# Query transposes ahead of the output projection, and query rotation ahead of a remainder, in the attention of a macaron layer

## The chip, the cores and the metric

The kernel runs on one core of a Trainium2 chip. The time is the device time of one launch, in microseconds (us), from three runs. The core has TensorE (PE, with its weight loads listed apart as PEld), VectorE (DVE), ScalarE (ACT), GpSimd (POOL), and a queue of DMA issues (SP). Each takes its own instructions in order, and they meet at semaphores.

## The reference

Input is `x` of shape (4, 512, 512) in fp32. Three sublayers follow each other, each on a layer norm of `x`:

```python
x = x + 0.5 * ffn(layernorm(x))      # dense 512x512 plus a gated sum of 4 low-rank (r=8) terms
x = x + attention(layernorm(x))      # 32 heads, latent key/value of 64, rotary part of 64
x = x + 0.5 * ffn(layernorm(x))      # the same weights as the first
# attention, for each head h:
c_q = xn @ w_q_down                                   # 192 wide
q   = [ (c_q @ w_q_up_nope_h) @ w_uk_h , rope(c_q @ w_q_up_rope_h) ]   # 64 + 64
k   = [ c_kv , rope(xn @ w_k_rope) ]                  # 64 + 64, shared by the heads
o_h = softmax(causal(q k^T / sqrt(192))) @ c_kv       # 512 x 64
y   = sum_h (o_h @ w_uv_h^T) @ w_out_h
```

## The kernel before

The weights are folded once: `w_uk` into the query projection (`wq1`, `wq2`), `w_uv` into the output (`wo`). Matmul operands are split into a rounded part (`_hi`) and its remainder (`_lo`), and a product is three matmuls: hi by hi, hi by lo, lo by hi. The batch of four is a loop; per batch element the attention (`attend`) goes over 16 pairs of heads, and then come the feed-forward steps.

One pair takes 5 slots (k = 0 to 4), in which the causal score tiles of its two heads are cut: widths 512, 512, 384+128, 384+128, 256+256 (`MEMBERS`). The order of the work is written out by hand as one function `work(g, u)` for each engine, u the slot in a body of 4 pairs; body 0 and body 3 are written out, bodies 1 and 2 are one loop. In slot u:

- PE computes the scores of slot u (L870 to L872), the queries of the next pair in k = 0 and k = 2 (`q_products`, L840, 10 matmuls, half of the rows each), the product with the values in k = 3 (`pv`, L906), the transposes of the probabilities of slot u-3 (L891, 4 of them), in k = 1 and k = 4 one of four row tiles of the output projection (`output`, L932, 6 matmuls of 512 columns), and in k = 1 and k = 3 the transposes of the query half (`q_transposes`, L852, 4 of them).
- DVE takes the row maxima (L1342), inverts row sums (L1297), subtracts for the remainders `qT_lo` (L1290) and `oT_lo` (L1351), does the rotary products of the query half (`q_rotary`, 4 instructions, L1279 and L1282), copies some transposed probabilities (L598) and adds the output to `x` (L1301).
- ACT does the exponentials (L1078), the other copies of transposed probabilities (L596), the plain part of the query half (`q_latent`, L1041), and the rounded parts `qT_hi` (L1047) and `oT_hi` (L1058).
- POOL adds the two rotary products (`halves`, L674, writes `q_tok`) and scales the probabilities (L701).

So a query half goes from PE (L840, PSUM bank `q_ps`) to DVE (`q_rotary`) and ACT (`q_latent`), from DVE to POOL (L674), and back to PE (L852), which waits for `q_tok_set` and `q_lat_set`; then ACT and DVE round it (L1047, L1290) for the scores of the next pair. `output` has only pairs 3 to 15 (and the tail) to run in, and the queries of the last pair are made in pair 14.

Of the kernel before, what the change touches and what calls it, by code (L numbers as in the profile page):

```python
# [103 lines left out]
def build(nc, hidden, w_q_down, w_q_up_nope, w_q_up_rope, w_kv_down, w_k_rope, w_uk, w_uv, w_out,  # L104
          W_base, b_base, lora_A, lora_B, router_W, router_b, domain_prior, active,
          rope_cos, rope_sin, out):
    with ExitStack() as ctx:
# [445 lines left out]
        def known(g, u, least):  # L553

            return not isinstance(g, int) or BODY * g + u >= least

        def within(g, u, most):

            return not isinstance(g, int) or BODY * g + u <= most
# [5 lines left out]
        def output_rows(u):  # L565

            p, k = u // UNITS, u % UNITS
            slots = OUT_SLOT if u < BODY else OUT_SLOT_TAIL
            return 2 * ((p + 1) % 2) + slots[k] if k in slots else None
# [33 lines left out]
        with nc.Block() as block:  # L603
# [111 lines left out]
            def _(pe):  # L715
# [127 lines left out]
                def q_transposes(b, n, half, opening):  # L843
                    m = 32 * b + 2 * n + half
                    pe.wait_ge(q_tok_set, m + 1)
                    pe.wait_ge(q_lat_set, m + 1)
                    if not opening:
                        pe.wait_ge(qT_hi_set, m)
                        pe.wait_ge(qT_lo_set, m)
                    for h in range(2):  # L850
                        for tt in range(2):
                            last = nc.tensor.transpose(qT_ps[:, (2 * h + tt) * P:(2 * h + tt + 1) * P],  # L852
                                                       q_tok[:, tt, h, :], ident[:])
                    last.then_inc(qT_done, 1)
# [20 lines left out]
                def bank_copies(b, g, v):  # L875

                    pair = 16 * b + BODY_PAIRS * g + v // UNITS
                    return 3 * pair + ACT_COPIES[v % UNITS], 2 * pair + DVE_COPIES[v % UNITS]

                def transpose_probs(b, g, v):  # L880
                    pe.wait_ge(prob_scaled, 80 * b + BODY * g + v + 1)
                    if known(g, v, 2):
                        by_act, by_dve = bank_copies(b, g, v - 2)
                        if (v - 2) % UNITS in ACT_BANKS:
                            pe.wait_ge(probT_by_act, by_act)
                        else:
                            pe.wait_ge(probT_by_dve, by_dve)
                    for h, i, c in MEMBERS[v % UNITS]:
                        for j in range(i + 1):
                            at = slice(c + j * P, c + (j + 1) * P)  # L890
                            last = nc.tensor.transpose(probT_ps[v % 2][:, at], prob[v % RING][:, at], ident[:])  # L891
                    last.then_inc(probT_done, 1)
# [58 lines left out]
                def attend(b):  # L951
                    def work(g, u):
                        k, p = u % UNITS, u // UNITS
                        if within(g, u, SLOTS - 1):
                            scores(b, g, u)
                        queries = within(g, u, UNITS * LAST_PAIR - 1)
                        n = BODY_PAIRS * g + p + 1
                        if k in (0, 2) and queries:
                            q_products(b, n, k // 2, False)
                        if k == PV_SLOT and known(g, u, UNITS):  # L960
                            pv(b, g, p - 1)
                        if known(g, u, T_LAG) and within(g, u, SLOTS - 1 + T_LAG):
                            transpose_probs(b, g, u - T_LAG)
                        if output_rows(u) is not None and known(g, u, 3 * UNITS):
                            output(b, g, p, output_rows(u))
                        if k in (1, 3) and queries:
                            q_transposes(b, n, k // 2, False)
                    attention((b, pe), work, TAIL)
                    last_outputs(b)

# [124 lines left out]
            def _(dve):  # L1095
# [174 lines left out]
                def q_rotary(b, n, half):  # L1270
                    m = 32 * b + 2 * n + half
                    dve.wait_ge(q_done, m + 1)
                    if not (isinstance(n, int) and n == 0 and half == 0):
                        dve.wait_ge(qT_done, m)
                    for tt in range(2):
                        t = 2 * half + tt
                        q = q_ps[:, tt * 256:(tt + 1) * 256].rearrange("p (h r) -> p h r", h=2)[:, :, KVL:HD] \
                            .rearrange("p h (k f) -> p h k f", k=2)
                        nc.vector.tensor_tensor(q_tok[:, tt, :, KVL:HD].rearrange("p h (k f) -> p h k f", k=2), q,  # L1279
                                                cos_sb[:, t, :].unsqueeze(1).unsqueeze(1).broadcast_to([P, 2, 2, HALF]),  # L1280
                                                ALU.mult)
                        last = nc.vector.tensor_tensor(q_sin[:, 2 * tt:2 * tt + 2, :, :], q,  # L1282
                                                       sin_sb[:, t, :, :].unsqueeze(1).broadcast_to([P, 2, 2, HALF]),
                                                       ALU.mult)
                    last.then_inc(q_rot_set, 1)

                def qT_low(b, n, half, par):
                    dve.wait_ge(qT_hi_set, 32 * b + 2 * n + half + 1)
                    at = slice(half * 256, (half + 1) * 256)
                    nc.vector.tensor_tensor(qT_lo[par][:, :, at], qT_ps.rearrange("p (h q) -> p h q", h=2),  # L1290
                                            f32(qT_hi[par][:, :, at]), ALU.subtract).then_inc(qT_lo_set, 1)
# [36 lines left out]
                def attend(b, more):  # L1328
                    def work(g, u):
                        k, p = u % UNITS, u // UNITS  # L1330
                        last_slot = first(BODIES - 1 - g) and u == BODY + TAIL - 1
                        if last_slot and more:
                            next_stats(b)
                        n1 = BODY_PAIRS * g + p + 1
                        queries = within(g, u, UNITS * LAST_PAIR - 1)
                        if within(g, u, SLOTS - 1):
                            dve.wait_ge(scores_ps, 80 * b + BODY * g + u + 1)
                            nc.vector.memset(wait_slots[:, u % RING:u % RING + 1], 0.0)
                            for m, (_, i, c) in enumerate(MEMBERS[k]):
                                w = (i + 1) * P  # L1340
                                bank = score_ps[u % 2][:, c:c + w]
                                last = nc.vector.tensor_tensor_reduce(bank, bank, mask[:, S - w:S], -1.0, HIGHEST,  # L1342
                                                                      ALU.add, ALU.min, neg_max[:, u % RING, m:m + 1])
                            last.then_inc(neg_max_set, 1)
                        if known(g, u, 1) and within(g, u, SLOTS):
                            inverse_sums(b, g, u - 1)
                        if k in (2, 4) and queries:
                            qT_low(b, n1, k // 2 - 1, (p + 1) % 2)
                        if k == 0 and known(g, u, 2 * UNITS):
                            dve.wait_ge(oT_hi_set, 16 * b + BODY_PAIRS * g + p - 1)  # L1350
                            nc.vector.tensor_tensor(oT_lo[oT_buffer(p - 2)][:], o_ps, f32(oT_hi[oT_buffer(p - 2)][:]),  # L1351
                                                    ALU.subtract).then_inc(oT_lo_set, 1)
                        if k in (0, 2) and queries:
                            q_rotary(b, n1, k // 2)
                        if last_slot and more:
                            row_moments(DOWN - 1).then_inc(var_set, 1)
                        v = u - T_LAG
                        if known(g, u, T_LAG) and within(g, u, SLOTS - 1 + T_LAG) and v % UNITS not in ACT_BANKS:
                            copy_probT(dve, nc.vector, b, g, v)
                        if output_rows(u) is not None and known(g, u, 3 * UNITS):  # L1360
                            add_output(b, output_group(g, p), output_rows(u))
                    attention((b, dve), work, TAIL)

                dve.wait_ge(mask_set, 1)
# [29 lines left out]
```

## Time and profile before

| | us |
|---|---|
| median of 3 runs (lowest, highest) | 1339.07 (1338.54, 1340.23) |
| the profiled execution's own time | 1338.54 |
| its span, first to last instruction | 1336.6 |
| PE busy | 1200.8 (90%) |
| DVE busy | 849.3 (64%) |
| ACT busy | 638.9 (48%) |
| POOL busy | 513.5 (38%) |
| mean granted TensorE clock, as a share of full speed | 0.968 |

Each row of the timeline is an instruction or a run of like ones: start, length, engine, line, what is written and read. A matmul's end is modelled, and the next one starts before it, so distances on PE are taken from start to start. A bracket tells how long the engine had been idle and which instruction ended it.

### The profile page before, as it was taken

What the parts mean: (1) busy time and instruction counts of PE and PEld (TensorE: products, weight loads), DVE (VectorE), ACT (ScalarE), POOL (GpSimd) and SP (SyncE); (2) the same over time, 40 slices, a digit from 0 to 9 for tenths busy, and PEclk for the clock granted to TensorE, in tenths of its full rate; (3) what the DMA queues carried; (4) which work ended last, traced back from release to release, by engine and by line L of the source; (5) the groups of instructions that cost most, each with busy time, mean ns of one, the idle gap of its engine ahead of it and who ended that gap; (6) DMA issues with size and microseconds to landing.
All of it is one profiled execution on the core that took longest, in us unless ns stands there. A gap on an engine that the chain in (4) does not pass through costs nothing.

```text
span 1336.6 us, 27786 instructions
## 1 busy us (share of the span) xinstructions
PE 1200.8 (90%) x8424; PEld 1013.3 (76%) x8424; DVE 849.3 (64%) x3266; ACT 638.9 (48%) x1810; POOL 513.5 (38%) x821
## 2 busy tenths in 40 slices
PE   3587899999988799999989699999989789999996
PEld 3465788888777688888768678888869678888876
DVE  1564666667667566676667466676666666666755
ACT  1433555555413455555513365555532365555641
POOL 0311544444312454444422254444430254544430
PEclk8798999999989899999989899999998899999998
DMA  9251000000000000000010000000010000000000
GB/s 270 84 154 59 1 1 1 0 0 2 33 24 10 3 2 1 0 0 1 2 32 33 3 1 1 0 0 1 1 33 33 1 1 1 1 0 0 2 1 32
DMA packets 21232, 27.64 MB, mean 21 GB/s; under 512 B 9942, under 2 KB 11734, under 8 KB 20474
## 3 DMA queue, kind: packets, MB, share of 16 engines
q1 hardware_dynamic: 16922, 17.98, 4.2%
q10 hardware_dynamic: 4192, 8.19, 2.1%
q8 instruction: 62, 1.02, 0.3%
q14 instruction: 56, 0.46, 0.1%
HBM read 21.97 MB, written 4.19 MB: 20 GB/s over the span
## 4 chain that ended last, share of the span: by engine, by line
PE 67%; issue 15%; DVE 10%; ACT 3%; POOL 2%; DVEq 0%; POOLq 0%; ACTq 0%
PE Y L932 12%; PE Y L906 10%; PE XZ L891 9%; PE Y L840 8%; PE XZ L870 5%; PE Y L747 5%; PE XZ L872 4%; PE XZ L871 4%; PE XZ L747 3%; PE Y L852 3%; PE XZ L720 1%; PE Y L793 1%; DVE small L1342 1%; DVE qT_lo L1290 1%; DVE XZ L1342 1%
## 5 line engine op out<-in xcount | busy, mean ns | idle before, releaser
L701 POOL TENSOR_TENSOR prob<-prob,small 128x512 f32<-128x512 f32 (+3 forms) x512 | 361.3, 722 | 433.9 <-DVE small L1297 432.9
L1342 DVE CUSTOM_DVE_ANT_0 XZ<-XZ,mask 128x512 f32<-128x512 f32 (+3 forms) x512 | 244.3, 508 | 286.4 <-issue 283.3
L1078 ACT ACTIVATE prob<-XZ,small 128x512 f32<-128x512 f32 (+3 forms) x512 | 267.1, 526 | 288.4 <-DVE small L1342 288.3
L870 PE MATMUL XZ<-kT_hi,qT_hi 128*128 128x512 f32 (+3 forms) x512 | 186.9, 365 | 25.4 <-DVE qT_lo L1290 14.9
L891 PE MATMUL XZ<-ident,prob 128*128 128x128 f32 x1280 | 195.6, 275 | 0.2
L872 PE MATMUL XZ<-kT_hi,qT_lo 128*128 128x512 f32 (+3 forms) x512 | 166.8, 326 | 0.0
L871 PE MATMUL XZ<-kT_lo,qT_hi 128*128 128x512 f32 (+3 forms) x512 | 166.2, 325 | 0.0
L891 PEld LDWEIGHTS XZ<-ident,prob 128*128 128x128 f32 x1280 | 147.6, 140 | 21.1 <-POOL prob L701 7.3
L906 PE MATMUL Y<-probT,ckv 128*64 128x384 f32 (+2 forms) x1280 | 152.3, 384 | 8.7 <-ACT probT L596 8.0
L596 ACT ACTIVATE probT<-XZ 128x512 f32<-128x512 f32 x192 | 114.8, 598 | 79.5 <-PE XZ L891 77.2
L906 PEld LDWEIGHTS Y<-probT,ckv 128*64 128x64 f32 x1280 | 84.0, 136 | 71.5 <-issue 44.9
L674 POOL TENSOR_TENSOR q_tok<-q_tok,q_sin 128x256 f32<-128x256 f32 x128 | 93.6, 731 | 115.6 <-DVE q_sin L1282 115.1
L870 PEld LDWEIGHTS XZ<-kT_hi,qT_hi 128*128 128x128 f32 x512 | 98.0, 191 | 46.2 <-issue 41.1
L932 PE MATMUL Y<-wo_hi,oT_hi 128*128 128x512 f32 (+1 forms) x256 | 111.1, 434 | 1.6 <-DVE x_sb L1301 1.4
L1301 DVE TENSOR_TENSOR x_sb<-Y,x_sb 128x512 f32<-128x512 f32 x128 | 87.8, 686 | 38.7 <-PE Y L932 38.5
L872 PEld LDWEIGHTS XZ<-kT_hi,qT_lo 128*128 128x128 f32 x512 | 98.0, 191 | 6.0
L932 PE MATMUL Y<-wo_hi,oT_lo 128*128 128x512 f32 (+1 forms) x256 | 101.0, 394 | 0.0
L1078 ACT ACTIVATION_READ_ACCUMULATOR prob<-XZ,small 128x1 f32 x512 | 100.3, 196 | 0.0
L932 PE MATMUL Y<-wo_lo,oT_hi 128*128 128x512 f32 (+1 forms) x256 | 100.2, 391 | 0.0
L871 PEld LDWEIGHTS XZ<-kT_lo,qT_hi 128*128 128x128 f32 x512 | 98.8, 193 | 0.2
L852 PE MATMUL Y<-ident,q_tok 128*128 128x128 f32 x512 | 79.2, 278 | 18.4 <-POOL q_tok L674 18.4
L1047 ACT ACTIVATE qT_hi<-Y 128x512 fp32r<-128x512 f32 x128 | 76.2, 596 | 39.2 <-PE Y L852 38.9
(203 smaller groups left out, 2512.5 us busy)
## 6 DMA issues: line engine op xcount, KB each, us to landing
wout_nat<-in_L_attn_w_out_dram SPq DMA_DIRECT2D x8, 1024.0 KB, 5.9
out_dram<-x_sb SPq DMA_DIRECT2D x16, 256.0 KB, 2.0
x_next<-_attn_hidden_states_dram SPq DMA_DIRECT2D x12, 256.0 KB, 3.1
nope_a<-_L_attn_w_q_up_nope_dram ACTq DMA_DIRECT2D x2, 1024.0 KB, 14.1
wbase_nat<-in_L_ffn_W_base_dram ACTq DMA_DIRECT2D x1, 1024.0 KB, 5.5
nope_b<-_L_attn_w_q_up_nope_dram ACTq DMA_DIRECT2D x2, 512.0 KB, 13.1
rope_a<-_L_attn_w_q_up_rope_dram ACTq DMA_DIRECT2D x1, 1024.0 KB, 10.7
rope_bb<-_L_attn_w_q_up_rope_dram ACTq DMA_DIRECT2D x2, 512.0 KB, 13.1
```

The source lines that it names most:

```text
L596: do.activation(probT_unit(v), bank_unit(v), ACT.Copy).then_inc(probT_by_act, 1)
L701: last = nc.gpsimd.tensor_tensor(prob[u % RING][:, c:c + w], prob[u % RING][:, c:c + w], inv_sum[:, u % RING, m:m + 1].broadcast_to([P, w] ...
L747: last = nc.tensor.matmul(banks_of(s, first(b + 1))[:, half, 0:z - a], xt[s % 2][:, c, :], w[:, c, a:z], start=(c == 0 and j == 0), stop=( ...
L852: last = nc.tensor.transpose(qT_ps[:, (2 * h + tt) * P:(2 * h + tt + 1) * P], q_tok[:, tt, h, :], ident[:])
L870: nc.tensor.matmul(bank[:, c:c + w], high, kT_hi[:, 0:w], start=True, stop=False)
L871: nc.tensor.matmul(bank[:, c:c + w], high, kT_lo[:, 0:w], start=False, stop=False)
L872: last = nc.tensor.matmul(bank[:, c:c + w], low, kT_hi[:, 0:w], start=False, stop=True)
L891: last = nc.tensor.transpose(probT_ps[v % 2][:, at], prob[v % RING][:, at], ident[:])
L906: last = nc.tensor.matmul(o_ps[64 * h:64 * h + 64, column * P:(column + n) * P], ckv[:, j, :], probT[:, HEAD_BLOCKS * h + at:HEAD_BLOCKS * ...
L932: last = nc.tensor.matmul(bank, o[buffer][:, rows], w, start=(k == 0 and j == 0), stop=(k == 1 and j == 2))
L1078: last = nc.scalar.activation(prob[u % RING][:, c:c + w], score_ps[u % 2][:, c:c + w], ACT.Exp, bias=neg_max[:, u % RING, m:m + 1], scale= ...
L1342: last = nc.vector.tensor_tensor_reduce(bank, bank, mask[:, S - w:S], -1.0, HIGHEST, ALU.add, ALU.min, neg_max[:, u % RING, m:m + 1])
```

## The change

Two pieces of hand-written order are moved, and nothing is added or removed. On PE, `q_transposes` goes ahead of `output` inside a slot; they share only slot k = 1. On DVE, `q_rotary` goes ahead of the subtraction for `oT_lo`; they share only slot k = 0.

```diff
@@ PE, work(g, u) @@
                             transpose_probs(b, g, u - T_LAG)
+                        if k in (1, 3) and queries:
+                            q_transposes(b, n, k // 2, False)
                         if output_rows(u) is not None and known(g, u, 3 * UNITS):
                             output(b, g, p, output_rows(u))
-                        if k in (1, 3) and queries:
-                            q_transposes(b, n, k // 2, False)
@@ DVE, work(g, u) @@
                             qT_low(b, n1, k // 2 - 1, (p + 1) % 2)
+                        if k in (0, 2) and queries:
+                            q_rotary(b, n1, k // 2)
                         if k == 0 and known(g, u, 2 * UNITS):
                             dve.wait_ge(oT_hi_set, 16 * b + BODY_PAIRS * g + p - 1)
                             nc.vector.tensor_tensor(oT_lo[oT_buffer(p - 2)][:], o_ps, f32(oT_hi[oT_buffer(p - 2)][:]),
                                                     ALU.subtract).then_inc(oT_lo_set, 1)
-                        if k in (0, 2) and queries:
-                            q_rotary(b, n1, k // 2)
```

PE, slot k = 1 of a pair of the loop's body, before. `prob` are the scaled probabilities, `q_tok` the finished query half, `wo` and `oT` the operands of the output projection:

```order
L891 MATMUL XZ<-ident,prob_106 128x128 x3
L919 ISA
L922 ISA [waits oT_lo_set,oT_hi_set]
L932 ISA [waits y_added]
L932 MATMUL Y<-wo_hi,oT_hi_109 128x512
...
L932 MATMUL Y<-wo_hi,oT_lo_113 128x512
L845 REGISTER_ALU
L852 MATMUL Y<-ident,q_tok 128x128 [waits qT_hi_set,qT_lo_set,q_lat_set,q_tok_set]
L852 MATMUL Y<-ident,q_tok 128x128 x3
L863 REGISTER_ALU
L870 MATMUL XZ<-kT_hi,qT_hi_117 128x384 [waits prob_set]
```

The same place in the changed kernel:

```order
L891 MATMUL XZ<-ident,prob_106 128x128 x3
L845 REGISTER_ALU
L852 MATMUL Y<-ident,q_tok 128x128 [waits qT_hi_set,qT_lo_set,q_lat_set,q_tok_set]
L852 MATMUL Y<-ident,q_tok 128x128 x3
L919 ISA
L922 ISA [waits oT_lo_set,oT_hi_set]
L932 ISA [waits y_added]
L932 MATMUL Y<-wo_hi,oT_hi_109 128x512
...
L932 MATMUL Y<-wo_hi,oT_lo_113 128x512
L863 REGISTER_ALU
L870 MATMUL XZ<-kT_hi,qT_hi_117 128x384 [waits prob_set]
```

The instruction with the wait for `q_tok_set` now stands right behind the transposes of the probabilities, and the six output matmuls behind it.

DVE, slot k = 0, as the difference (the subtraction's line number moves with the edit):

```order
-L1351 TENSOR_TENSOR oT_lo_111<-Y,oT_hi_108 128x512
-L1272 REGISTER_ALU
-L1279 TENSOR_TENSOR q_tok<-Y,cos_sb 128x2x64
-L1282 TENSOR_TENSOR q_sin<-Y,sin_sb 128x128
-L1279 TENSOR_TENSOR q_tok<-Y,cos_sb 128x2x64
-L1282 TENSOR_TENSOR q_sin<-Y,sin_sb 128x128
+L1272 REGISTER_ALU
+L1279 TENSOR_TENSOR q_tok<-Y,cos_sb 128x2x64
+L1282 TENSOR_TENSOR q_sin<-Y,sin_sb 128x128
+L1279 TENSOR_TENSOR q_tok<-Y,cos_sb 128x2x64
+L1282 TENSOR_TENSOR q_sin<-Y,sin_sb 128x128
+L1353 TENSOR_TENSOR oT_lo_111<-Y,oT_hi_108 128x512
```

The subtraction has moved from ahead of the four rotary instructions to behind them.

## Rows read from the trace of the kernel before

**Rows 1.** The page: engines over the whole span, and the chain that ended last.

```profile
PE 1200.8 (90%) x8424; PEld 1013.3 (76%) x8424; DVE 849.3 (64%) x3266; ACT 638.9 (48%) x1810; POOL 513.5 (38%) x821
PE 67%; issue 15%; DVE 10%; ACT 3%; POOL 2%; DVEq 0%; POOLq 0%; ACTq 0%
```

**Rows 2.** Stretches: length, busy us of PE, PEld, DVE, ACT, POOL, PE clock, DMA.

```profile
171.00:356.00 185.00, 182.59 (x1288) 153.36 (x1287) 123.14 (x506) 105.00 (x299) 88.58 (x124) 1.00 0.00 1
450.00:460.00 10.00, 8.47 (x63) 7.70 (x62) 7.18 (x32) 6.45 (x20) 5.75 (x9) 1.00 0.01 2
```

**Rows 3.** The tile q_tok on POOL in the stretch 171:356: count, durations min/median/max.

```profile
L674 POOL TENSOR_TENSOR q_tok<-q_tok,q_sin x24: 727/732/742, 171.0 to 339.8; 128x256 f32<-128x256 f32 x24
```

**Rows 4.** Timeline of PE, slots 0 and 1 of a pair with output.

```profile
511.85 0.28 PE L840 MATMUL Y<-wq,cq_lo 128*128 x1
...
513.11 0.60 PE L891 MATMUL XZ<-ident,prob 128*128 128x128 f32 x4
513.46 0.48 PE L932 MATMUL Y<-wo_hi,oT_hi 128*128 x1
...
514.71 0.39 PE L932 MATMUL Y<-wo_hi,oT_lo 128*128 x1
514.94 0.60 PE L852 MATMUL Y<-ident,q_tok 128*128 128x128 f32 x4
515.29 0.42 PE L870 MATMUL XZ<-kT_hi,qT_hi 128*128 128x384 f32 x1
```

**Rows 5.** Timeline of POOL, the same slots.

```profile
511.86 1.19 POOL L701 TENSOR_TENSOR prob<-prob,small 128x256 f32<-128x256 f32 x2 [1.41 <-DVE small L1297]
513.23 0.73 POOL L674 TENSOR_TENSOR q_tok<-q_tok,q_sin 128x256 f32<-128x256 f32 x1 [0.19 <-DVE q_sin L1282]
```

**Rows 6.** Timeline of DVE, the same slots and the next.

```profile
511.69 0.67 DVE L1351 TENSOR_TENSOR oT_lo<-Y,oT_hi 128x512 fp32r<-128x512 f32 x1
512.28 0.28 DVE L1279 TENSOR_TENSOR q_tok<-Y,cos_sb 128x128 f32<-128x128 f32 x1
...
512.87 0.28 DVE L1282 TENSOR_TENSOR q_sin<-Y,sin_sb 128x128 f32<-128x128 f32 x1
513.31 0.69 DVE L1342 CUSTOM_DVE_ANT_0 XZ<-XZ,mask 128x512 f32<-128x512 f32 x1 [0.17 <-issue]
...
515.14 0.69 DVE L1301 TENSOR_TENSOR x_sb<-Y,x_sb 128x512 f32<-128x512 f32 x1 [0.46 <-PE Y L932]
516.39 0.56 DVE L1342 CUSTOM_DVE_ANT_0 XZ<-XZ,mask 128x384 f32<-128x384 f32 x1 [0.56 <-issue]
```

**Rows 7.** Timeline of PE, slot 1 of pair 2 of a batch element (no output).

```profile
469.35 0.60 PE L891 MATMUL XZ<-ident,prob 128*128 128x128 f32 x4
470.26 0.66 PE L852 MATMUL Y<-ident,q_tok 128*128 128x128 f32 x4 [0.31 <-POOL q_tok L674]
470.67 0.42 PE L870 MATMUL XZ<-kT_hi,qT_hi 128*128 128x384 f32 x1
```

**Rows 8.** Timeline, slots 0 and 1 of pair 1 (no output, no oT_lo).

```profile
454.33 0.28 PE L840 MATMUL Y<-wq,cq_lo 128*128 128x256 f32 x1
...
454.65 0.29 DVE L1279 TENSOR_TENSOR q_tok<-Y,cos_sb 128x128 f32<-128x128 f32 x1 [0.41 <-PE Y L840]
...
455.59 0.60 PE L891 MATMUL XZ<-ident,prob 128*128 128x128 f32 x4
455.62 0.72 POOL L674 TENSOR_TENSOR q_tok<-q_tok,q_sin 128x256 f32<-128x256 f32 x1
...
456.39 0.66 PE L852 MATMUL Y<-ident,q_tok 128*128 128x128 f32 x4 [0.21 <-POOL q_tok L674]
```

**Rows 9.** Timeline of ACT, slots 1 and 2 of the pair of Rows 4.

```profile
513.18 0.38 ACT L1041 ACTIVATE q_tok<-Y 128x256 f32<-128x256 f32 x1
...
515.57 0.60 ACT L1047 ACTIVATE qT_hi<-Y 128x512 fp32r<-128x512 f32 x1 [0.69 <-PE Y L852]
517.30 0.58 ACT L1078 ACTIVATE prob<-XZ,small 128x384 f32<-128x384 f32 x1 [1.12 <-DVE small L1342]
```

**Rows 10.** Waits of PE over the whole span: us in total, times, longest.

```profile
PE Y L852 <- POOL q_tok L674: 18.4, 24, 1.8
PE Y L906 <- ACT probT L596: 8.0, 15, 1.2
```

## The prediction

> **What bounds the kernel now.** I read the engines' busy time and the chain that ended last first [rows 1]: PE is busy 90% of the span and carries 67% of the chain, and no other engine is above 64%. Then the stretches, to see whether that is so where the change is. In 171 to 356 us, which are pairs 3 to 15 of the first batch element, PE is busy 182.59 of 185 us at a granted clock of 1.00, DVE 123.14 [rows 2]. PE is the bound there and has next to no idle time; the stretches of the other three elements look the same. So what counts is whether the change makes PE do less (it doesn't: the instructions are the same) or wait more or less. The third view is the timeline of one pair, engine by engine, and the fourth the waits of PE.
>
> **How the query half stands to PE before.** In the pair of [rows 4] the last query product starts at 511.85 and its modelled end is 512.13. DVE starts the rotary products at 512.28, right behind the `oT_lo` subtraction of 511.69, and starts the last at 512.87, which ends at 513.15 [rows 6]. POOL adds from 513.23 to 513.96 [rows 5], ACT's part of the half is over earlier, at 513.18 + 0.38 = 513.56 [rows 9]. PE is through with the probability transposes and starts the output at 513.46, 0.50 us before `q_tok` is ready. It doesn't matter, since six output matmuls stand in between, 513.46 to 514.94 = 1.48 us, and the query transposes come 0.98 us after `q_tok` is ready. The output matmuls are the cover of the chain DVE, POOL, and the change takes that cover away.
>
> **The PE edit.** `q_transposes` and `output` share only slot 1, of pairs 3 to 14: the output isn't known before pair 3, and pair 15 makes no queries. The trace agrees: 24 additions for `q_tok` in the stretch that begins with pair 3, two to a pair, so 12 pairs [rows 3]; times 4 batch elements, 48 places. At each, PE now wants `q_tok` 0.35 us after the start of the probability transposes (513.11 to 513.46, [rows 4]), and not 1.83 us after.
>
> Three places in the trace of before show what this costs, since pairs without output already have the new order:
> - Pair 2 has the subtraction ahead of the rotary products and no output. From the probability transposes to the query transposes it takes 470.26 - 469.35 = 0.91 us in place of 0.35, so 0.56 us are lost, and the transposes of the half then take 0.41 to the next matmul [rows 7] and not 0.35 (514.94 to 515.29, [rows 4]): 0.06 more behind a wait. Sum 0.62.
> - Pair 1 has no subtraction, so its rotary products start as soon as PE is done: the product of 454.33 ends at 454.61, DVE starts at 454.65. Here it is 456.39 - 455.59 = 0.80 us [rows 8], 0.45 lost, and with the 0.06 behind it 0.51.
> - The pair with output confirms the first: `q_tok` at 513.96, plus the 0.05 from POOL's end (456.34) to PE's start in [rows 8], is 514.01, and 514.01 - 513.46 = 0.55.
>
> **The DVE edit.** Without the subtraction ahead of it, the rotary part would be free to go 0.59 us earlier (511.69 to 512.28, [rows 6]), and that would be enough to have `q_tok` at 513.37, before PE asks. But it can't go before its input is there: 512.13 plus the 0.04 of [rows 8] is 512.17, so it moves by 0.11 us, not by 0.59. POOL is free from 513.05 (511.86 + 1.19, [rows 5]) and lets it. That is just the step from pair 2 to pair 1 above, 0.91 to 0.80. I therefore take the 0.51 of pair 1 for each of the 48 places: both edits together give its very order. 48 x 0.51 = 24.5 us.
>
> For pair 2 the DVE edit alone acts, and takes 0.11 us off the wait that is there: 4 x 0.11 = 0.4 us gained.
>
> What is late behind it: the subtraction now starts 512.96 or so (the last rotary start of 512.87 less 0.11, plus 0.20) and is over at 513.63; its readers are the output, which now starts after 514.3, and a later `pv`. The row maximum of slot 1, of 513.31, is next on DVE and starts at about 513.55, 0.25 us late. Its exponential is wanted by the scores of slot 3 and by POOL in slot 2, some 3 us on, so I cost this at nothing; if that cover failed it would be at most 0.25 x 48 = 12 us. The addition to `x` waits for the output, and the row maximum of slot 2 is queued behind it on DVE. From the last output matmul (514.71) the addition starts 0.43 later and takes 0.69, 1.12 together; the scores of slot 2 now follow that matmul directly, start about 0.23 after it and need 1.10 (515.29 to 516.39) until DVE can read them, 1.33 together. So the addition is over 0.2 us before it could hold anything up: nothing.
>
> What is early: `qT_hi` and `qT_lo` of the half come about 1 us sooner. ACT and DVE do them between other work; ACT sat idle 1.12 us before the exponential of slot 2, for DVE's row maximum and not for its own work [rows 9]. Nothing gained.
>
> After the wait PE also has to compute the addresses of the output's weights, which before went on during other matmuls. The four transposes (0.35 us) lie over it. No row shows this order; I bound it by 0 and by another 0.35 us, as if the addresses took as long as the transposes and none of it lay under them. I take 0: in [rows 7] the scores behind the transposes need an address too, and the 0.41 has it in it.
>
> One rule may be weighed against the 0.06: the Trainium skill, "TensorE: Matmul & The Clock Gate", on the engine queue depths, says that PE's queue can pull weight loads ahead of matmuls in flight. By it the next weights would be ready as soon as the wait is over, and the term would be 48 x 0.45 = 21.6 us; [rows 7] show 0.41 against 0.35 behind a real wait, so the row is followed.
>
> **The sum.** Profiled execution 1338.54 + 24.5 - 0.4 = 1362.6 us. The profiled execution lies 0.5 us under the median of the three runs, 1339.07; so 1362.6 to 1363.1, and I say 1363. Its own range is 1359 (0.45 at each place, without the 0.06) to 1370 (0.65, the 0.55 of the third place and 0.1 of addresses).
>
> **The rivals.**
> - *More than the wait.* The late row maximum (0.25 us) comes onto the path as well, or most of the address term: 48 x 0.76 = 36.5, so 1375. For it: DVE's maximum feeds ACT and through it POOL. Against: the cover of some 3 us above, and for the addresses the 0.41. 0.10.
> - *Given back later.* PE waits 8.0 us for ACT's copies of transposed probabilities ahead of `pv`, 15 times [rows 10]; a PE that waits in slot 1 might find them ready in slot 3. That gives 24.1 - 8.0 = 16, so 1355. Against: those copies hang on the scores of slot 2, which move with PE. 0.09.
> - *No wait at all.* The modelled end of the query products is late, the rotary part really moves by 0.59 us, `q_tok` is ready at 513.37 and pair 2 loses its wait too: 4 x 0.56 = 2.2 us gained, 1336.3, within the noise. Against: pair 1, where nothing is ahead of DVE, and it still starts 0.04 after that end. 0.05.
> - *Faster.* The query half is ready 1 us sooner, so `qT_hi` no longer sits in ACT's way, the copies of slot 2 come early enough and the 8.0 us of waits ahead of `pv` go, with no new wait in slot 1: 1338.5 - 8.0 = 1331 at best. It decides from the point where `qT_hi` ends after the row maximum of slot 2; now it ends at 516.17, and the exponential starts at 517.30 because of DVE [rows 9]. 0.03.
> - The forecast: 0.73.
> The granted clock is no rival: in 450 to 460 us PE waits at each pair, is busy 8.47 of 10 us, and is granted 1.00 [rows 2].
>
> **How the numbers follow.** The likeliest case gives 1363. For the range, 8 in 10: 1355 to 1371 takes in the whole of its own range, and the rival that gives back 8 us at its lower end. A measurement of this kernel tells about 0.2% (2.7 us) from no change. Faster 0.03 from the last rival; same 0.05 from the case without a wait; slower 0.92.
>
> **What the profile would show.** Right: PE's wait for POOL's `q_tok` at L852 grows from 24 times to some 70, by about 0.2 us of idle time each in the bracket, as in [rows 8] (0.45 by starts); the distance from L891 to L852 in slot 1 is 0.80 us in pairs 3 to 14; a pair there takes 0.5 us longer; PE busy stays near 1200 us. The rotary products start 0.04 us behind the query products. Wrong: no such wait, or L852 0.35 us behind L891 (the rotary part was early enough); or the waits there but the pair no longer than before (given back, then the waits at L906 shrink); or a granted clock below 1.00 in these stretches.

## The result, and the profile after

| | before | changed |
|---|---|---|
| median, us (lowest to highest of 4 runs) | 1339.65 (1338.54 to 1342.04) | 1361.53 (1359.52 to 1362.86) |
| profiled execution's own time, us | 1338.54 | 1361.4 |
| its span, us | 1336.6 | 1359.5 |

The ratio is 1.016, with a 95% interval of 1.0139 to 1.018: the change makes the kernel 21.9 us slower. The forecast was 1363, in a range of 1355 to 1371.

The page of the changed kernel, its busy line and the chain that ended last by engine:

```profile
PE 1212.1 (89%) x8424; PEld 1014.2 (75%) x8424; DVE 851.1 (63%) x3266; ACT 629.7 (46%) x1810; POOL 512.1 (38%) x821
issue 36%; POOL 27%; PE 24%; DVE 6%; ACT 1%; POOLq 1%; DVEq 0%; ACTq 0%
```

Against [rows 1] no engine has more instructions, but the chain has turned over: PE carried 67% of it and now 24%, and POOL 27% where it had 2%. PE now waits for POOL in each of pairs 3 to 14 too, and the chain goes back through POOL's additions and scalings. The waits of PE, us in total, times and the longest, against [rows 10]:

```profile
PE Y L852 <- POOL q_tok L674: 30.4, 72, 1.8
PE Y L906 <- ACT probT L596: 8.1, 15, 1.2
```

48 new waits for `q_tok`, and those ahead of `pv` as before. Now the place itself: PE in slots 0 and 1 of a pair with output, to be read beside [rows 4].

```profile
535.16 0.28 PE L840 MATMUL Y<-wq,cq_lo 128*128 x1
...
536.18 0.40 PE L872 MATMUL XZ<-kT_hi,qT_lo 128*128 128x512 f32 x1
536.41 0.60 PE L891 MATMUL XZ<-ident,prob 128*128 128x128 f32 x4
537.22 0.66 PE L852 MATMUL Y<-ident,q_tok 128*128 128x128 f32 x4 [0.21 <-POOL q_tok L674]
537.63 0.48 PE L932 MATMUL Y<-wo_hi,oT_hi 128*128 x1
...
539.10 0.34 PE L870 MATMUL XZ<-kT_hi,qT_hi 128*128 128x384 f32 x1
...
539.91 0.34 PE L840 MATMUL Y<-wq_hi,cq_hi 128*128 x1
```

From L891 to L852 it takes 0.81 us where 0.35 us are needed, and from L852 to the next matmul 0.41 where it took 0.35. The bracket shows only 0.21 us. The loss is 0.46: a matmul's end is modelled, and the modelled end of the four transposes that started at 536.41 is 537.01, inside the wait. Who looks for lost time in brackets on PE sees half of it here; distances from start to start show all.

DVE and POOL at the same place, against [rows 5] and [rows 6]:

```profile
535.47 0.29 DVE L1279 TENSOR_TENSOR q_tok<-Y,cos_sb 128x128 f32<-128x128 f32 x1 [0.42 <-PE Y L840]
...
536.27 0.68 DVE L1353 TENSOR_TENSOR oT_lo<-Y,oT_hi 128x512 fp32r<-128x512 f32 x1
536.88 0.69 DVE L1342 CUSTOM_DVE_ANT_0 XZ<-XZ,mask 128x512 f32<-128x512 f32 x1
...
539.30 0.69 DVE L1301 TENSOR_TENSOR x_sb<-Y,x_sb 128x512 f32<-128x512 f32 x1 [1.06 <-PE Y L932]
540.12 0.56 DVE L1342 CUSTOM_DVE_ANT_0 XZ<-XZ,mask 128x384 f32<-128x384 f32 x1
```

```profile
536.43 0.73 POOL L674 TENSOR_TENSOR q_tok<-q_tok,q_sin 128x256 f32<-128x256 f32 x1
```

The rotary products now wait for PE's query products (535.47, 0.03 us behind the modelled end at 535.44), which is why they could not go 0.59 us earlier. POOL ends at 537.16 and PE starts 0.06 later. The addition to `x` (539.30) is over at 539.99, before the row maximum of slot 2 at 540.12, as forecast. The stretch of the first batch element:

```profile
172.00:364.00 192.00, 187.00 (x1299) 155.21 (x1297) 124.16 (x510) 103.42 (x301) 88.36 (x125) 1.00 0.00 1
```

The granted clock is 1.00 as in [rows 2]: the waits did not cost any clock.

**Where the 22.9 us of the profiled executions are.** Between the first and the last `pv` of the four batch elements the changed kernel takes 22.9 us more; what differs outside of that adds up to nearly nothing. I added up the start-to-start distances of the 48 places in both traces:

| stretch in slot 1 | before, us | changed, us | difference |
|---|---|---|---|
| from L891 to what follows, 48 x 0.35 against 0.81 or more | 17.0 | 40.0 | +23.0 |
| the transposes L852 to what follows | 17.0 | 21.0 | +4.0 |
| the six output matmuls to what follows | 70.6 | 70.7 | +0.1 |
| the scores of slot 2 to what follows | 42.8 | 39.0 | -3.7 |
| pair 2, four times 0.91 to 0.81 | | | -0.4 |
| sum | | | +23.0 |

The fourth row was not in the forecast. The scores of slot 2 begin with three matmuls of 384 columns; right behind transposes the first of them takes 0.26 us to the next start, right behind output matmuls 0.18.

The first two rows hold more than a wait of one size. At 37 of the 48 places L852 stands 0.80 to 0.82 us behind L891, at the other 11 it is 0.89 to 0.97: there (pair 12 of the first three batch elements, pairs 4 to 11 of the last) DVE starts the rotary products 0.12 to 0.13 us behind the modelled end of the last query product and not 0.04. Why it does was not looked into. And at 12 places (pairs 5, 7, 9 and 11 of the first three batch elements) the transposes take 0.50 to 0.56 us to the first output matmul, at the other 36 0.41 or 0.42. In these pairs PE's instruction stream (PEldq) has the waits for `oT` and the addresses of the output's weights to work out in registers, and it gets to them only when the wait for `q_tok` is over. Here are the matmuls of pair 5 and four such records:

```profile
521.89 0.66 PE L852 MATMUL Y<-ident,q_tok 128*128 128x128 f32 x4 [0.22 <-POOL q_tok L674]
522.45 0.49 PE L932 MATMUL Y<-wo_hi,oT_hi 128*128 x1
```

```profile
L919 PEldq FUSED_REGOPS  x1: 108/108/108, 521.9 to 521.9; - x1
L920 PEldq EVENT_SEMAPHORE  x1: 51/51/51, 522.1 to 522.1; - x1
L922 PEldq FUSED_REGOPS  x1: 73/73/73, 522.2 to 522.2; - x1
L932 PEldq FUSED_REGOPS  x1: 51/51/51, 522.3 to 522.3; - x1
```

(In the lines of PEldq, the three numbers are the shortest, median and longest duration in ns, and the start follows.) The last of the four ends 0.50 us after the transposes start, and the matmul follows 0.06 behind it. In pairs 5, 7, 9 and 11 of the last batch element, where the number of the element is known and the same records are shorter, the last one ends after 0.35 or 0.36 us, and the transposes take 0.41 or 0.42 as elsewhere.

### The profile page after: what moved, and what is told of

The parts are those of the page before. It is cut to its first block, busy times and chain, and to the rows that moved or that the text cites. A ratio compares the mean times of both kernels' runs of the same rounds, so it can differ in the third digit from the quotient of the medians.

```text
span 1359.5 us, 27786 instructions
## 1 busy us (share of the span) xinstructions
PE 1212.1 (89%) x8424; PEld 1014.2 (75%) x8424; DVE 851.1 (63%) x3266; ACT 629.7 (46%) x1810; POOL 512.1 (38%) x821
## 4 chain that ended last, share of the span: by engine, by line
issue 36%; POOL 27%; PE 24%; DVE 6%; ACT 1%; POOLq 1%; DVEq 0%; ACTq 0%
POOL prob L701 20%; POOL q_tok L674 6%; PE Y L747 5%; PE Y L932 4%; PE XZ L747 3%; PE Y L906 3%; PE XZ L891 2%; PE XZ L720 1%; PE Y L793 1%; PE Y L840 1%; DVE x_sb L1301 1%; DVE stats L1106 1%; PE XZ L870 1%; PE Y L852 1%; PE XZ L872 1%
## 5 line engine op out<-in xcount | busy, mean ns | idle before, releaser
L870 PE MATMUL XZ<-kT_hi,qT_hi 128*128 128x512 f32 (+3 forms) x512 | 181.8, 355 | 25.0 <-DVE qT_lo L1290 14.9
L891 PE MATMUL XZ<-ident,prob 128*128 128x128 f32 x1280 | 195.5, 275 | 0.2
L872 PE MATMUL XZ<-kT_hi,qT_lo 128*128 128x512 f32 (+3 forms) x512 | 166.1, 324 | 0.0
L891 PEld LDWEIGHTS XZ<-ident,prob 128*128 128x128 f32 x1280 | 147.5, 140 | 21.1 <-POOL prob L701 7.3
L906 PE MATMUL Y<-probT,ckv 128*64 128x384 f32 (+2 forms) x1280 | 152.3, 384 | 8.6 <-ACT probT L596 8.1
L906 PEld LDWEIGHTS Y<-probT,ckv 128*64 128x64 f32 x1280 | 84.1, 136 | 71.2 <-issue 44.0
L932 PE MATMUL Y<-wo_hi,oT_hi 128*128 128x512 f32 (+1 forms) x256 | 111.3, 435 | 1.6 <-DVE x_sb L1301 1.4
L852 PE MATMUL Y<-ident,q_tok 128*128 128x128 f32 x512 | 81.7, 283 | 30.4 <-POOL q_tok L674 30.4
L872 PEld LDWEIGHTS XZ<-kT_hi,qT_lo 128*128 128x128 f32 x512 | 97.2, 190 | 5.8
L932 PE MATMUL Y<-wo_hi,oT_lo 128*128 128x512 f32 (+1 forms) x256 | 100.9, 394 | 0.0
L932 PE MATMUL Y<-wo_lo,oT_hi 128*128 128x512 f32 (+1 forms) x256 | 100.0, 391 | 0.0
L1290 DVE TENSOR_TENSOR qT_lo<-Y,qT_hi 128x512 fp32r<-128x512 f32 x128 | 86.1, 672 | 12.1 <-ACT qT_hi L1047 12.1
```

The costliest lines, as they stand in the source:

```text
L870: nc.tensor.matmul(bank[:, c:c + w], high, kT_hi[:, 0:w], start=True, stop=False)
L872: last = nc.tensor.matmul(bank[:, c:c + w], low, kT_hi[:, 0:w], start=False, stop=True)
L906: last = nc.tensor.matmul(o_ps[64 * h:64 * h + 64, column * P:(column + n) * P], ckv[:, j, :], probT[:, HEAD_BLOCKS * h + at:HEAD_BLOCKS * ...
L932: last = nc.tensor.matmul(bank, o[buffer][:, rows], w, start=(k == 0 and j == 0), stop=(k == 1 and j == 2))
```

## The experiments

e1 to e4 were timed together, e5 to e7 together and e8 to e11 together, each group with the kernel before on the same chip; its median was 1339.39, 1338.23 and 1339.48 us. A difference between kernels of two groups is good to 1 or 2 us only. The question: is the cost a wait, whose size is the cover taken away, or is it the order itself?

**e1_pe_only and e2_dve_only: the two edits apart.**

```diff
 # e1_pe_only: PE as in the changed kernel, DVE as before
 # e2_dve_only: DVE as in the changed kernel, PE as before
```

> The PE edit alone: query transposes ahead of the output, rotary products still behind the oT_lo subtraction. Theory (a bare wait for q_tok in slot 1, the rotary part 0.11 us later than in the changed kernel): L891 to L852 takes 0.91 us at the 48 places in place of 0.81, pair 2 keeps its 0.91. 52 x 0.10 = 5.2 us more than the changed kernel: 1361.5 + 5.2 = about 1367, ratio 1.020. Rival (the DVE edit is what costs, by its late row maximum, and the PE edit is nearly free): 1340 to 1345.

> The DVE edit alone: rotary products ahead of the oT_lo subtraction, PE's order as before. Theory: only the wait of pair 2 shrinks, 0.91 to 0.81 at 4 places, 0.4 us gained; the row maximum of slot 1 is 0.3 us late and nobody waits: 1339.2, same. Rival (the late row maximum comes onto the path): up to 48 x 0.3 = 14 us slower, 1354.

Measured: e1 1366.89 us, ratio 1.019 (1.0132 to 1.0248). PE in slot 1:

```profile
537.91 0.60 PE L891 MATMUL XZ<-ident,prob 128*128 128x128 f32 x4
538.81 0.66 PE L852 MATMUL Y<-ident,q_tok 128*128 128x128 f32 x4 [0.30 <-POOL q_tok L674]
```

0.90 us, and 1367 was the theory's number. The DVE edit takes 0.09 us off most of the waits that the PE edit makes. At pair 12 of the first three batch elements it takes off more: in e1 the distance there is 1.72 to 1.93 us, in the changed kernel 0.90 or 0.91. The subtraction ahead of the rotary products waits there for ACT's `oT_hi`, and they with it:

```profile
309.81 0.69 DVE L1351 TENSOR_TENSOR oT_lo<-Y,oT_hi 128x512 fp32r<-128x512 f32 x1 [0.81 <-ACT oT_hi L1058]
310.42 0.28 DVE L1279 TENSOR_TENSOR q_tok<-Y,cos_sb 128x128 f32<-128x128 f32 x1
```

Neither the prediction nor the expectation had this: it is 0.9 us in three places, some 2.7 of the 6.1 us by which the 48 distances of e1 (46.1 us) exceed those of the changed kernel (40.0).

e2 came out at 1350.95 us, ratio 1.0083 (1.006 to 1.0107): neither theory's value, and not 1339. Its rival had the right sign with the wrong mechanism. PE waits at another place:

```profile
517.14 0.60 PE L891 MATMUL XZ<-ident,prob 128*128 128x128 f32 x4
518.06 0.49 PE L932 MATMUL Y<-wo_hi,oT_hi 128*128 x1 [0.33 <-DVE oT_lo L1353]
```

The first output row of an odd pair (t = 0) needs `oT_lo` of the pair before it, and asks for it ahead of its first matmul. With the rotary products ahead, the subtraction on DVE is late:

```profile
517.00 0.68 DVE L1353 TENSOR_TENSOR oT_lo<-Y,oT_hi 128x512 fp32r<-128x512 f32 x1
```

It ends at 517.68, 0.19 us after PE would have begun (517.14 + 0.35 = 517.49), and still PE begins at 518.06, 0.38 after its end. The trace has what lies between, three records of PE's instruction stream behind the wait:

```profile
L920 PEldq EVENT_SEMAPHORE  x1: 51/51/51, 517.7 to 517.7; - x1
L922 PEldq FUSED_REGOPS  x1: 73/73/73, 517.8 to 517.8; - x1
L932 PEldq FUSED_REGOPS  x1: 51/51/51, 518.0 to 518.0; - x1
```

The first starts at 517.72, 0.04 us after the subtraction, the last ends at 518.01, and the matmul follows 0.05 us later. So these records take 0.29 us of the 0.38. In pair 3, which is written out and not in the loop, only the first of them is there, and the same delay of 0.19 to 0.20 us costs 0.34 us in place of 0.57. The distances from L891 to L932 add up to 29.8 us at the 48 places against 17.0 before: 12.8 us, all of it in the 24 odd pairs. In the changed kernel the same late `oT_lo` is there and unseen, since the output comes after the wait for `q_tok`.

**e3_one_ahead and e4_three_ahead: the cover given back in part.**

```diff
-                        if k in (1, 3) and queries:
-                            q_transposes(b, n, k // 2, False)
-                        if output_rows(u) is not None and ...:
-                            output(b, g, p, output_rows(u))
+                        here = k in (1, 3) and queries
+                        if output_rows(u) is not None and ...:
+                            output(..., 1 or 3 if here else None, lambda: q_transposes(...))  # behind that many matmuls
+                        elif here:
+                            q_transposes(b, n, k // 2, False)
```

> The changed kernel with the query transposes behind the first of the six output matmuls. Theory (the wait is the cover taken away, us for us): one output matmul covers 0.32 of the 0.45 us, 0.13 remains plus 0.06 behind a wait and up to 0.09 for one more change of shape in the row: 48 x 0.19 to 0.28 = 9 to 13 us over before, 1349 to 1353. Rival (the order itself costs, by weight loads or shapes, and not the wait): 1360.

> The changed kernel with the query transposes behind the third of the six output matmuls, 0.78 us of cover against 0.45 needed. Theory: no wait is left at L852 in slot 1 of pairs 3 to 14, PE's waits for q_tok are back to 24; only the change of shape (up to 0.09 at 48 places, 4 us) may show: 1339 to 1344. Rival (the order itself costs): 1360.

Measured: e3 1356.51 us, ratio 1.0111 (1.0054 to 1.0169); e4 1351.71 us, ratio 1.0084 (1.0061 to 1.0108). Both missed, 3.5 and 7.7 us above the top of their ranges. In e4 the waits for `q_tok` are back to 24 times, as expected, but its PE shows e2's wait:

```profile
516.89 0.60 PE L891 MATMUL XZ<-ident,prob 128*128 128x128 f32 x4
517.82 0.49 PE L934 MATMUL Y<-wo_hi,oT_hi 128*128 x1 [0.33 <-DVE oT_lo L1357]
```

As soon as output matmuls stand ahead of the query transposes again, the DVE edit's own cost shows: from L891 to the first output matmul the 48 distances add up to 29.4 us in e3 and 29.6 in e4, as in e2, against 17.0 before. So the doses had to be repeated with DVE's order as before:

**e8_three_dve_before and e10_one_dve_before.**

```diff
 # as e4_three_ahead and e3_one_ahead, and on DVE:
-                        if k in (0, 2) and queries:
-                            q_rotary(b, n1, k // 2)
                         if k == 0 and known(g, u, 2 * UNITS):
...
+                        if k in (0, 2) and queries:
+                            q_rotary(b, n1, k // 2)
```

> Query transposes behind the third output matmul, and DVE's order as before. The three-ahead kernel with the DVE edit had no wait for q_tok left and still was 12 us slower than before. Theory (those 12 us are the output's wait for oT_lo, which the DVE edit makes late): without the DVE edit nothing is left but up to 4 us of shape changes, 1339 to 1343. Rival (a query transpose in the midst of the output costs by itself): 1351.

> Query transposes behind the first output matmul, DVE's order as before. Theory: q_tok is needed 0.55 us after the probability transposes' usual end, one matmul covers 0.32, 0.23 is left plus 0.06 behind a wait and up to 0.09 for shape: 48 x 0.29 to 0.38 = 14 to 18 us, 1353 to 1357. Rival (the order itself costs the same wherever it is split): the same as the kernel with three ahead.

Measured: e8 1340.94 us, ratio 1.0008 (0.9998 to 1.0018); e10 1355.38 us, ratio 1.0112 (1.0093 to 1.013). Both in the theory's ranges. In e8 the wait is gone at 45 of the 48 places; at pair 12 of the first three batch elements, where the subtraction waits for ACT, L852 still starts 0.5 to 0.7 us late. PE in slot 1 of e10:

```profile
534.28 0.60 PE L891 MATMUL XZ<-ident,prob 128*128 128x128 f32 x4
534.64 0.48 PE L934 MATMUL Y<-wo_hi,oT_hi 128*128 x1
535.17 0.66 PE L852 MATMUL Y<-ident,q_tok 128*128 128x128 f32 x4
535.58 0.47 PE L934 MATMUL Y<-wo_lo,oT_hi 128*128 x1
535.89 0.39 PE L934 MATMUL Y<-wo_hi,oT_lo 128*128 x1
```

From L891 to L852 it is 0.89 us, as in e1 (0.90) without any matmul between: `q_tok` is ready at a fixed moment, and the output matmul fills 0.3 us of the wait. No bracket stands at L852, though it starts 0.53 us after the matmul ahead of it, where in e3, which has the same order on PE, the distance goes down to 0.31: that matmul's modelled 0.48 us hide a wait of some 0.2 us.

**e5_earlier: more cover taken away.**

```diff
+                        if k == 1 and queries:
+                            q_transposes(b, n, 0, False)
                         if known(g, u, T_LAG) and ...:
                             transpose_probs(b, g, u - T_LAG)
-                        if k in (1, 3) and queries:
-                            q_transposes(b, n, k // 2, False)
+                        if k == 3 and queries:
+                            q_transposes(b, n, 1, False)
```

> The changed kernel with the query transposes of slot 1 moved one step further forward, ahead of the probability transposes (all pairs 0 to 14). Theory (PE waits for a fixed time of q_tok): the 0.35 us of the probability transposes go from ahead of the wait to behind it at 48 places, and pairs 0 to 2 lose as much at 8 or more: 0.35 x 56 = 20 us over the changed kernel, 1381. Rival (PE gives the time back at a later wait): 1362 to 1366.

Measured: 1383.24 us, ratio 1.0336 (1.0319 to 1.0354). 21.7 us over the changed kernel, near the theory's 20. PE's wait for `q_tok`:

```profile
545.34 0.40 PE L872 MATMUL XZ<-kT_hi,qT_lo 128*128 128x512 f32 x1
546.38 0.66 PE L852 MATMUL Y<-ident,q_tok 128*128 128x128 f32 x4 [0.64 <-POOL q_tok L674]
```

From L872 to L852 it is 1.04 us. In the changed kernel the step from L872 to the transposes of the probabilities took 0.23 (536.18 to 536.41), so 0.81 are lost here: the 0.46 of the changed kernel and the 0.35 of the cover taken away.

**e7_half_add: a shorter way to q_tok.** The kernel leaves out the rotary sum of one of the two row tiles of each first query half.

```diff
+                    if half == 0:
+                        rot, sin = rot[:, 0:2], q_sin[:, 0:2, ::-1, :]
+                    else:
+                        sin = q_sin[:, :, ::-1, :]
-                    nc.gpsimd.tensor_tensor(rot, rot, q_sin[:, :, ::-1, :], ALU.add).then_inc(q_tok_set, 1)
+                    nc.gpsimd.tensor_tensor(rot, rot, sin, ALU.add).then_inc(q_tok_set, 1)
```

> The changed kernel with POOL adding only the first of the two row tiles of the first query half (128 of 256 columns; the other tile's rotary sum is left out). Theory (the wait is for the end of POOL's addition): the addition takes about 0.40 us in place of 0.73, so PE waits 0.33 us less at 52 places in slot 1 and 4 to 8 more: 1361.5 - 17 = about 1344. Rival (PE waits for ACT's part of the half, or for something else): 1360.

Measured: 1345.73 us, ratio 1.0057 (1.0041 to 1.0074), 15.8 us under the changed kernel.

```profile
530.23 0.60 PE L895 MATMUL XZ<-ident,prob 128*128 128x128 f32 x4
530.77 0.66 PE L856 MATMUL Y<-ident,q_tok 128*128 128x128 f32 x4
```

```profile
530.26 0.46 POOL L678 TENSOR_TENSOR q_tok<-q_tok,q_sin 128x128 f32<-128x128 f32 x1
```

The addition took 0.46 us (not 0.40), 0.27 less than 0.73, and the distance fell from 0.81 to 0.54, by the same 0.27. So the wait is for POOL's addition; ACT's part of the half is not what PE waits for.

**e9_low_wait_late: the DVE edit alone, its own wait covered.**

```diff
                     if t == 0:
                         pe.wait_ge(oT_hi_set, 16 * b + 2 * two + 2)
-                        pe.wait_ge(oT_lo_set, 16 * b + 2 * two + 2)
+                        pe.wait_ge(oT_lo_set, 16 * b + 2 * two + 1)
...
                     for j, (o, w) in enumerate(((oT_hi, w_hi), (oT_hi, w_lo), (oT_lo, w_hi))):
+                        if low is not None and j == 2:
+                            pe.wait_ge(oT_lo_set, low)     # low = 16 * b + 2 * two + 2, for t = 0, k = 1
```

> The DVE edit alone, with the output's wait for the second pair's oT_lo moved from ahead of its first matmul to ahead of its sixth, the only one that reads it. Theory (the DVE edit alone costs 11 us because the output of odd pairs waits for oT_lo): five matmuls, 1.2 us, cover the wait of 0.3 to 0.6 us, so L891 to L932 is back to 0.35 us at all 48 places: 1339. Rival (the late row maximum costs, not oT_lo): 1350.

(The loop in the second half of the diff is that of `output_products`.) Measured: 1336.66 us, ratio 0.9988 (0.9969 to 1.0007). The distances from L891 to L932 are 0.35 us at all 48 places again and add up to 17.0 us. The 11 us of e2 were the wait for `oT_lo`. That e9 is faster than before isn't shown, as the interval takes in 1; in the traces the stretches from the first to the last `pv` are 1.3 us shorter in all. The step from the `pv` of pair 13 to that of pair 14 gives most of it, 13.13 against 13.43 us in the first three batch elements and 12.98 against 13.15 in the last.

**e6_pv_late and e11_all_covered: what is to be had.**

```diff
 # e6_pv_late, on the kernel before; e11_all_covered, on e9_low_wait_late
-                        if k == PV_SLOT and known(g, u, UNITS):
-                            pv(b, g, p - 1)
                         if known(g, u, T_LAG) and ...:
                             transpose_probs(b, g, u - T_LAG)
+                        if k == PV_SLOT and known(g, u, UNITS):
+                            pv(b, g, p - 1)
```

> The kernel before with pv behind the probability transposes of its slot 3. In before L872 to L906 takes 0.29 us in 46 or so of the pairs, 0.56 at 12 and 1.51 at 4, where a switch without a wait takes 0.12 elsewhere. Theory (pv waits for ACT's copy at every pair, and four transposes of 0.35 us cover it): 48 x 0.17 + 12 x 0.44 + 4 x 0.4 = 15 us gained, 1325. Rival (0.29 is the price of that switch, and only the bracketed waits of 8.1 us are real): 12 x 0.27 + 4 x 0.35 = 4.6 us gained, 1335.

> A candidate: the DVE edit with the late wait for oT_lo, PE's query transposes where they were, and pv behind the probability transposes of slot 3. Theory: the 6.7 us that moving pv gave stay, and the DVE edit gives its 0.4 us at pair 2: 1331. Rival (the edits share a limit that shows once pv is out of the way): 1335 to 1340.

Measured: e6 1331.49 us, ratio 0.9952 (0.9936 to 0.9969). Nearer to the rival's 1335 than to the theory's 1325. The step into `pv` is hardly cheaper in the common pair:

```profile
517.64 0.62 PE L891 MATMUL XZ<-ident,prob 128*128 128x128 f32 x4
518.20 2.38 PE L906 MATMUL Y<-probT,ckv 128*64 128x384 f32 x20
```

```profile
517.17 0.60 ACT L596 ACTIVATE probT<-XZ 128x512 f32<-128x512 f32 x1
```

0.56 us for four transposes where 0.35 is usual, though ACT's copy is over at 517.77, 0.43 us before `pv`: most of the 0.29 us from L872 to L906 that I had taken for a hidden wait is a price of that step that stays. The common pair takes 14.69 us and not 14.74. Of the waits of PE for ACT's copies, the eleven of 0.28 us are gone, and the four of 1.24 are down to 0.78, 3.1 us in all where it was 8.0. One of those four, before:

```profile
353.36 0.87 PE L906 MATMUL Y<-probT,ckv 128*64 128x384 f32 x4 [1.24 <-ACT probT L596]
```

e11 came to 1327.04 us, ratio 0.9902 (0.9885 to 0.9919): 1% faster than before, 4 us better than expected. In its trace a pair takes 14.69 us (14.74 before), the first pair of a loop turn 14.72 (15.05 before), and the two stretches between `pv` at the end of a batch element 12.69 and 10.03 us (13.43 and 10.43 before). Of these, e6 alone has all but one: its stretch from pair 13 to pair 14 is 13.00 us, so 0.3 us per batch element come with the edit of e9. From the first to the last `pv` of the four batch elements e6 saves 9.3 us and e11 10.9. The 1.6 us between them is what the traces show of the DVE edit with its late wait; the rest of the 4 us lies outside the attention or in the spread of the runs, and no run tells which.

## Why the prediction was right, and where it was not

- *PE is the bound, the six output matmuls are the cover.* Shown: giving back half of them brings the time back (e8, 1.0008), giving back one brings part of it (e10), and taking another 0.35 us away adds 21.7 us (e5).
- *48 places, 0.45 us each from pair 1.* At 37 places L852 stands 0.80 to 0.82 us behind L891, where pair 1 had 0.80 [rows 8], at 11 places 0.89 to 0.97. 23.0 us in all, against 48 x 0.45 = 21.6. Pair 1 of the same kernel was the changed order in advance; this made the number. That the rotary products would start 0.04 us behind the query products at every place was wrong for the 11.
- *0.06 behind the wait.* It was 0.41 against 0.35 at 36 places, as [rows 7] had it. The addresses, which I had put at 0, are the further part: at the 12 places where the register work above is longer than the transposes it is 0.50 to 0.56. 4.0 us in all against 2.9.
- *What the sum lacked.* A credit of 3.7 us, since the scores of slot 2 now follow 512-column matmuls and not transposes. With the 1.4 and 1.1 us that the two terms above were short, 24.5 - 0.4 becomes the 22.9 measured, so part of the closeness of 1363 is luck: two terms too small and a credit left out partly cancel. [rows 4] hold 0.26 us for that first matmul (515.29 to 515.55); I had no row ready for the other case, though the way from L932 to the next L932 is there.
- *The DVE edit gains 0.11 us at pair 2 and costs nothing.* Right in the changed kernel, since the output comes after `oT_lo` there. But the reason I gave is the whole of it: once the output does not wait for `q_tok`, the edit costs 11 us by itself (e2). I did not carry this over to the expectations of e2, e3 and e4, which all missed by it. Nor had I seen what the edit gives at pair 12, where it keeps the rotary products from waiting for ACT's `oT_hi` (e1).
- *Late row maximum, late addition to x: nothing.* The row maximum of slot 1 is late and nobody waits; e9, which keeps it and covers `oT_lo`, shows no cost.
- *No return at pv.* L906 waits 8.1 us, 15 times, as before.
- *The range.* Its own lower end, by its own terms, is 1338.5 + 21.6 - 0.4 = 1359.7 and not 1359; nothing rests on this.
- *Signs.* Waits at L852 72 times (some 70 said), bracket 0.21 us, a pair some 0.4 to 0.6 us longer (0.5 said), clock 1.00: as said. PE's busy time was to stay near 1200 us and is 1212.1: the modelled ends reach into the waits, so part of the waiting is counted as busy.

The Trainium skill ("TensorE: Matmul & The Clock Gate", on engine queue depths), by which weight loads may be pulled ahead, was weighed against the 0.06 and would have given 21.6 us for the terms of the PE edit. The trace shows 0.41 us and more behind each wait, so whatever is pulled ahead does not take that part away; the 0.06 us lie between the first and the second of the four transposes, 0.17 us apart behind the wait and 0.11 before. The measured 22.9 lies between the two sums, but for another reason, the credit at the scores.

## What to carry to other kernels

In a pipeline by hand, an instruction may look as if moving it forward could only help its readers; ask first how long its own inputs take from the last thing that PE did, and which work covers that now. Look for a place in the same trace where the cover is already missing (a prologue, a first round): it gives the price before anything is built. And put a wait directly ahead of the instruction that reads the data, not ahead of the group: for `oT_lo` that was worth the whole cost of the DVE edit.

## What the runs showed of the hardware

- Idle brackets on PE understated these waits. Where starts show a loss of 0.46 us the bracket says 0.21, and in e10 a wait of some 0.2 us has none.
- A matmul's price, start to next start, depended on its predecessor. A 384-column one took 0.26 us behind transposes and 0.18 behind 512-column matmuls; a 512-column one 0.31 to 0.33 behind transposes (537.63 to 537.95) and 0.23 behind its like.
- After a wait, the four transposes took 0.41 us to the next matmul and not 0.35, and 0.50 to 0.56 where the register work for what follows took 0.44 to 0.50.
- In e2 `oT_lo` was ready 0.19 us after PE wanted it, and PE lost 0.57: 0.29 us of waits and register work in PE's instruction stream stood behind the delay and ahead of the matmul. Where one record stood there, in pair 3, the same delay cost 0.34.
